# Planning, zero fills and expert weights begun inside the first stage of a two-layer token tower; class rows laid out by token

## The chip, the cores and the metric

One core of one Trainium2 chip runs the whole program in one launch. The metric is the device time in microseconds (us); the kernel before took 3514.29 us as the median of three runs (3511.49 to 3517.15). Lower is better.

## The reference, cut to what matters

Everything is float32. 64 sequences of 128 tokens, width 192, pass through two layers.

```python
h = tok_embed(x, itok)                                   # word + position + gated second embedding
h = h + attn0(layernorm(h), ...)                         # 12 heads of 64, relation tables by place
# mixture of experts: 8 experts, 2 per token
logits = z @ gate_w + gate_b ; probs = softmax(logits)
topv, topi = top_k(probs, 2)
y_e = gelu(z @ w1[e] + b1[e]) @ w2[e] + b2[e]
v = clip(z @ v_w + v_b, -3, 3)                           # feeds a forward and a backward recurrence over the 128 tokens
h = h + sum_k topv_k * y_topi_k + bk_scale * (clip(G) @ out_w + out_b)
h = h + differential_attn(layernorm(h), ...)             # 24 half heads of 8
# last layer: the first 6 tokens of each sequence ("class tokens") go through pairs of small experts,
# the other rows through one feed-forward network
patch_out = gelu(patch @ moe0_W1 + b1) @ moe0_W2 + b2
for i in range(6):
    eouts = [gelu(tok_i @ A1_W[a] + A1_b[a]) @ A2_W[c] + A2_b[c] for a, c in PAIRS[i]]
    cls_out_i = sum(eouts * top1(softmax(tok_i @ G_W[i])))
```

## The kernel before

The program is a chain of stages; each is one or more blocks, and a block ends with a barrier of all engines, to which each engine comes through a drain of its own work. A block gives each engine one instruction list written by hand; semaphores order them.

**First stage, `embed_and_attend` (to 1489 us).** 64 sequences, one a step, unrolled. TensorE (PE) projects and attends, VectorE (DVE) and ScalarE (ACT) evacuate, GpSimd (POOL) gathers embedding rows and, eight steps behind, scatters each sequence's normalised rows to their experts' places in `zslots` in HBM, two indirect DMAs a sequence (L377). DVE's routing runs in groups of four sequences; `ranked` (L690ff) adds to `slotbase`, the running end of each expert's region, and `place` (L697ff) writes `slot_ids` and releases the scatters. SyncE (SP) only issues the loads at the start. After the last step come `out_proj`, `add_proj`, the routing of the last four sequences, and the last eight sequences' scatters; DVE at last waits for all of them.

**Second stage, `experts`, first block (L1050ff, 1490 to 1604 us).** Nothing here is pipelined with another stage. SP issues: the down weights of all experts `w2` (4.6 MB); then 56 loads for the later stages (`w_vo`, `w_down`, 2 `w_sub`, 16 pieces of `w_k`, 24 pieces of `w_q`, 12 of `w_up`), many of them runs of 8 elements or single elements; then it waits for the plan and writes zeros at the end of each expert's region and into a dump region, 16 fills in all, each of the 8 region fills behind a read of `region_end` into a register; then it waits until all has landed. Meanwhile DVE clears `w_q` and `w_k`, computes the plan (which of 136 tiles of 128 rows belongs to which expert: `tile_row`, `tile_expert`, and the shifted gather rows `yrows`; L1107 to L1148, eight of these steps on one partition with 1088 elements), and the coefficients of the recurrence (`coef`, L1149 to L1159), for which PE turns `vclip`.

**Second block (L1175ff, 1604 to 2262 us).** 136 tiles in a loop of pairs. SP loads a tile of 128 rows (`zt`) and stores results (`yt`); DVE copies the tile's expert's up weights (`weights`, L1238, 128x1158) and evacuates; PE does `turn` (two transposes), `up` (24 matmul records of 128 columns) and `down` (12 records of 192 columns); ACT does the gelu. POOL has nothing to do.

**Third stage, `differential_attention` (2271 to 3147 us), fourth, `feed_forward` (3151 to 3514 us).** In the fourth, `keep_class_tokens` (L2046) copies the six class rows of each sequence, transposed, into `zc`, in the order sequence, half, token. After the last group PE runs the gates (L2186, `zc` as the weights), `cls_up` (L2203, `zc` as the moving operand, five groups) and `cls_down` (L2215); DVE and one store finish the program.

An instruction of TensorE on float32 leaves two records in the profile; counts below are of records.

## Time and profile before

| | |
|---|---|
| median of 3 runs | 3514.29 us |
| the profiled execution: its time, its span | 3515.43 us, 3513.6 us |
| mean granted TensorE clock | 0.953 |
| PE busy | 3203.7 us (91%) |
| DVE, ACT, POOL busy | 1966.8, 1535.1, 999.9 us |
| last PE record of the first stage to the first `turn` of the second stage | 1469.4 to 1607.5 us |

Times are from the span's start. The clock is a share of 2.4 GHz, so 0.50 is 1.2 GHz. A name such as PEq, DVEq or SPq is the engine's sequencer, and work under it is issue, waits, branches and drains. "idle before" an instruction is followed by what ended it.

### The profile page before, as it was taken

The page shows a single profiled execution, that of the slowest core. Times are in us where ns is not written, and L with a number is a line of the kernel's source. Part 1 is how long each engine was busy: PE and PEld are TensorE (multiplying, and loading weights), DVE is VectorE, ACT ScalarE, POOL GpSimd, SP SyncE. Part 2 cuts the span into 40 slices and gives each one's busy share as a digit, 9 for nine tenths or more (in the row PEclk, how much of TensorE's full clock was granted, in tenths as well). Part 3 has the DMA queues.
Part 4 walks back from the last instruction along what each step waited for, and adds up shares of the span by engine and source line. Part 5 has one row for each costly group of instructions (what it writes and reads, how often), then busy time and mean ns, then how long its engine had stood idle before and what let it go on. Part 6 is the DMA issues. An engine that isn't in the chain of part 4 may idle for free. (4 is left out here: it accounts for less than half of the span.)

```text
span 3513.6 us, 99107 instructions
## 1 busy us (share of the span) xinstructions
PE 3203.7 (91%) x35488; PEld 2520.3 (72%) x35489; DVE 1966.8 (56%) x6035; ACT 1535.1 (44%) x4954; POOL 999.9 (28%) x1444
## 2 busy tenths in 40 slices
PE   3999999999999999506999999769999999979999
PEld 2888888888888888406988888646666666646667
DVE  2666666666666666323444444436777777752332
ACT  1444444444444444202333333236777777742221
POOL 1223333333333332200000000036666666620000
PEclk9999999999999999758999999869999999989997
DMA  5000000000000000111111111110000000000000
GB/s 119 9 12 18 18 18 18 18 18 18 18 18 18 18 19 17 37 54 54 40 41 41 40 42 41 35 68 25 19 18 17 17 17 17 17 7 17 20 19 16
DMA packets 95207, 96.08 MB, mean 27 GB/s; under 512 B 32150, under 2 KB 87544, under 8 KB 94361
## 3 DMA queue, kind: packets, MB, share of 16 engines
q1 hardware_dynamic: 77434, 57.20, 6.0%
q0 software_dynamic: 17408, 33.94, 3.4%
q8 instruction: 238, 3.90, 0.5%
q14 instruction: 127, 1.04, 0.1%
HBM read 56.97 MB, written 33.82 MB: 26 GB/s over the span
## 5 line engine op out<-in xcount | busy, mean ns | idle before, releaser
L1214 ACT ACTIVATE hT<-bank,wb 128x128 f32<-128x128 f32 x816 | 225.8, 376 | 540.3 <-ACTq L1210 540.3
L1443 POOL DMA_INDIRECT yrow<-yslots,yrows x128 | 140.0, 1094 | 830.5 <-POOLq L1328 789.7
L1622 DVE TENSOR_REDUCE nm<-bank 128x3 f32<-128x384 f32 x512 | 260.8, 551 | 137.7 <-PE bank L1761 137.7
L1310 PE MATMUL bank<-moe_w,hT 128*128 x1632 | 301.5, 335 | 0.0
L1310 PEld LDWEIGHTS bank<-moe_w,hT 128*128 128x128 f32 x1632 | 261.5, 190 | 16.6 <-issue 0.2
L458 ACT ACTIVATE probs<-bank,nmax 128x128 f32<-128x128 f32 x768 | 269.5, 399 | 2.7 <-ACTq L455 2.3
L1499 ACT ACTIVATE ex<-bank 128x384 f32<-128x384 f32 x512 | 223.9, 495 | 76.2 <-PE bank L1773 76.2
L106 POOL TENSOR_TENSOR ln_ve<-ln_mv,consts 128x1 f32<-128x1 f32 x192 | 36.4, 190 | 770.5 <-POOLq L105 770.5
L1761 PE MATMUL bank<-ke,qp 32*128 32x384 f32 x1024 | 241.0, 545 | 8.9 <-DVE nm L1622 1.6
L1773 PE MATMUL bank<-qe,kp 32*128 32x384 f32 x1024 | 237.3, 538 | 0.8 <-ACT ex L1499 0.8
L1293 PE MATMUL bank<-zT,wb 128*128 128x128 f32 x1632 | 210.7, 279 | 3.4 <-PEq L1287 0.4
L1293 PEld LDWEIGHTS bank<-zT,wb 128*128 128x128 f32 x1632 | 193.9, 193 | 17.6 <-issue 17.5
L818 PE MATMUL bank<-yT,wqkv 128*128 128x128 f32 x1536 | 203.2, 283 | 1.7 <-PEq L809 1.7
L1477 POOL TENSOR_TENSOR rr<-ms,consts 128x12 f32<-128x12 f32 x64 | 149.0, 2328 | 162.9 <-DVE ms L1688 162.9
L818 PEld LDWEIGHTS bank<-yT,wqkv 128*128 128x128 f32 x1536 | 186.7, 194 | 10.3 <-issue 2.6
L1238 DVE COPY wb<-moe_w 128x1158 f32 x136 | 104.1, 765 | 160.8 <-issue 88.4
L458 ACT ACTIVATION_READ_ACCUMULATOR probs<-bank,nmax 128x1 f32 x768 | 184.1, 240 | 0.0
L1280 PE MATMUL bank<-consts,zt 128*128 128x128 f32 x272 | 54.1, 282 | 115.3 <-PEq L1278 114.9
L450 ACT ACTIVATE vv<-bank 128x384 f32<-128x384 f32 x128 | 55.8, 489 | 231.6 <-ACTq L449 231.6
L849 PE MATMUL bank<-ka,qa 64*128 64x128 f32 x1536 | 156.4, 280 | 0.0
L2002 ACT ACTIVATE d_hT<-bank,w_up 128x512 f32<-128x512 f32 x96 | 60.8, 684 | 212.2 <-ACTq L1999 212.2
L593 DVE TENSOR_TENSOR qr<-bank,consts 64x384 f32<-64x384 f32 x256 | 141.8, 554 | 17.4 <-DVEq L590 14.8
(322 smaller groups left out, 7465.6 us busy)
## 6 DMA issues: line engine op xcount, KB each, us to landing
zt<-zslots SPq DMA_DIRECT2D x136, 96.0 KB, 1.9
yslots<-yt SPq DMA_DIRECT2D x136, 96.0 KB, 1.6
out<-ob SPq DMA_DIRECT2D x16, 366.0 KB
moe_w<-in_moe_w SPq DMA_DIRECT2D x1, 4608.0 KB, 13.6
moe_w<-in_a SPq DMA_DIRECT2D x1, 2910.0 KB
a<-in_a SPq DMA_DIRECT2D x1, 2880.0 KB
moe_w<-in_moe_w SPq DMA_DIRECT2D x2, 1152.0 KB
zslots<-zrow,slot_ids POOLq DMA_INDIRECT x128, 2.4
```

The lines of the kernel that those rows point to most:

```text
L458: last = act.activation(probs[:, P * n:P * n + P], ps[g][:, P * k:P * k + P], ACT.Exp, bias=nmax[:, n:n + 1], accum_out=psum_[:, n:n + 1])
L593: last = v.tensor_tensor(sides(qr)[half(e), h], trio(3 + e, half(h))[:, :, 0:P], active(half(h)), ALU.mult)
L818: pe.matmul(ps[3 + 2 * which + h][:, P * k:P * k + P], wqkv[:, at + P * m:at + P * m + P], yT[:, P * h:P * h + P], start=(k == 0), stop=Fa ...
L849: pe.matmul(ps[at // 4][:, P * (at % 4):P * (at % 4) + P], sides(qa, QSTEP)[half(e), h, k, 0:P], sides(ka)[half(e), h, k], start=True, sto ...
L1214: last = act.activation(hT[p][:, P * m:P * m + P], ps[2 * p + i][:, P * k:P * k + P], ACT.Gelu_apprx_tanh, bias=wb[p][:, F + HF + m:F + HF ...
L1293: pe.matmul(ps[2 * p + i][:, P * k:P * k + P], wb[p][:, P * m:P * m + P], zT[p][:, P * i:P * i + P], start=(k == 0), stop=False, skip_grou ...
L1310: last = pe.matmul(ps[4 + p][:, 0:D], hT[p][:, P * m:P * m + P], w2[:, bass.ds(e * (MT * D) + m * D, D)], start=(m == 0), stop=(m == MT - 1))
L1477: g.tensor_tensor(rr[:], ms[:], self.c("neg_half").to_broadcast([P, H1]), ALU.pow).then_inc(S["rr_in"], 1)
L1499: act.activation(spread(x)[:, t, 3 * r:3 * r + 3], ps[2 + i][:, 0:N3].rearrange("p (n j) -> p n j", j=P), ACT.Exp).then_inc(S[f"exp{i}"], 1)
L1622: v.tensor_reduce(out=nm[x % 2][:, at:at + 3], in_=ps[i][:, 0:N3].rearrange("p (n j) -> p n j", j=P), op=ALU.max, axis=AX, negate=True).th ...
L1761: pe.matmul(ps[i][:, 0:N3], qp[x % 2][rows, P * t:P * t + P], ke[x % 2][rows, N3 * t:N3 * t + N3], start=True, stop=True).then_inc(S[f"s_p ...
L1773: pe.matmul(ps[2 + i][:, 0:N3], kp[x % 3][rows, P * t:P * t + P], qe[x % 2][rows, N3 * t:N3 * t + N3], start=True, stop=True).then_inc(S[f ...
```

## The change

- **Plan within the first stage.** A new function `tiles()` on DVE computes the plan after `place` of the last group and before `shares` and `features`. The steps on one partition are replaced by steps on all 128 partitions with 16 elements (two tiles a partition), whose results PE turns with four transposes into bank 0. `region_end` is cast just before the last `place`.
- **Fills within the first stage.** A `zeros` tile is set at the start of the stage; the eight dump fills are issued then, the eight region fills after `region_end`.
- **Expert weights within the first stage.** `w2` now lies in a tile `shared` with `wqkv`, `wproj`, `qr`, `vv`, `probs` and `probsT` of the first stage, and is loaded by SP once the last `add_proj` is done. `a2`, `qe` and `cT` of the third stage lie in it afterwards.
- **Small loads on GpSimd.** The first block of `experts` is gone. Its 56 loads and the clearing of `w_q` and `w_k` are GpSimd's list in the loop's block.
- **The rest of that block** moves to the head of the loop's block: the clip and, after the first two evacuations, the coefficients on DVE; the turning matmuls on PE, into bank 5, ahead of `turn(0)`; the warming activation on ACT. PE waits for `coef_set` before the loop.
- **Class rows by token.** `zc` is laid out half, token, sequence, so that the 64 sequences of one token are contiguous.

```diff
@@ first stage, SP, after the loads at the start
+                sp.wait_ge(S["zeros_set"], 1)
+                sp.sem_inc(S["zeros_set"], -1)
+                for e in range(E):
+                    sp.dma_start(self.zslots[DUMP + P * e:DUMP + P * e + P, :], self.zeros[:]).then_inc(S["filled"], 16)
+                sp.wait_ge(S["attended"], 1)
+                sp.sem_inc(S["attended"], -1)
+                sp.dma_start(self.shared[:], ins["moe_w2"]).then_inc(T["w2_loaded"], 16)
+                sp.wait_ge(S["counted"], 1)
+                sp.sem_inc(S["counted"], -1)
+                for e in range(E):
+                    r = sp.value_load(region_end[0:1, e:e + 1], min_val=0, max_val=E * CAP)
+                    sp.dma_start(self.zslots[bass.ds(r, P), :], self.zeros[:]).then_inc(S["filled"], 16)
+                sp.wait_ge(S["filled"], 32 * E)
@@ first stage, DVE, at the start
+                v.memset(self.zeros[:], 0.0).then_inc(S["zeros_set"], 1)
+                own(v.tensor_tensor_reduce(out=junk[:, 0:P], in0=self.c("ident"), in1=self.c("step128")[:, 0:P], scale=1.0, scalar=0.0,
+                                           op0=ALU.mult, op1=ALU.add, accum_out=t128[:, 0:1]))
+                v.tensor_scalar(t128[:, 1:2], t128[:, 0:1], float(P * P), None, ALU.add)
@@ first stage, DVE, tiles()
+                    own(v.tensor_tensor(total, self.slotbase[:], self.c("ebase"), ALU.subtract))
+                    m = qa[:, 0:E * B].rearrange("p (e k) -> p e k", k=B)
+                    own(v.tensor_tensor(m, total.unsqueeze(2).to_broadcast([P, E, B]),
+                                        self.c("step128")[:, 0:B].unsqueeze(1).to_broadcast([P, E, B]), ALU.is_gt))
+                    own(v.tensor_reduce(out=count, in_=m, op=ALU.add, axis=AX))
...
+                    v.tensor_tensor(each(sel), at, both_columns(excl), ALU.is_ge)
...
+                    v.tensor_tensor(tiles4[:, 0:2], found[:, 4:6], found[:, 0:2], ALU.add).then_inc(S["tiles_found"], 1)
...
+                    for e in range(1, E):
+                        own(v.tensor_scalar(less, self.slots[:], float(e * CAP), step[:, e:e + 1], ALU.is_ge, ALU.mult))
+                        own(v.tensor_tensor(moved, moved, less, ALU.add))
+                        if e == 2:
+                            v.wait_ge(S["tiles_ps"], 1)
+                            v.sem_inc(S["tiles_ps"], -1)
+                            v.tensor_copy(self.tile_row[:], ps[0][0:1, 0:TILES])
+                            v.tensor_copy(self.tile_expert[:], ps[0][0:1, 2 * P:2 * P + TILES])
@@ first stage, DVE, tail
                 add_proj(B - 1)
+                v.sem_inc(S["attended"], 1)
...
                 ranked()
+                v.tensor_copy(region_end[:], self.slotbase[0:1, :]).then_inc(S["counted"], 1)
                 place(B - BATCH, RING - BATCH)
+                tiles()
@@ experts, loop's block, GpSimd (the first block is removed)
+                @block.gpsimd
+                def _(pool):
+                    pool.memset(self.w_q[:], 0.0)
+                    pool.memset(self.w_k[:], 0.0).then_inc(T["pool"], 1)
...
+                    for s in range(NSUB):
+                        n, t = s // 2, s % 2
+                        at = spread_column(s)
+                        pool.dma_start(wq5[:, :, t, n // 3, HS * (n % 3):HS * (n % 3) + HS], wq1[:, :, at:at + HS]
+                                     ).then_inc(T["l1_loaded"], 16)
...
+                    pool.wait_ge(T["l1_loaded"], 16 * (2 + 2 + 16 + NSUB + 6 + MT))
@@ feed_forward
-                        zc3 = zc[0:DH, :].rearrange("p (b c i) -> p b c i", c=2, i=NCLS)
+                        zc3 = zc[0:DH, :].rearrange("p (c i b) -> p b c i", c=2, i=NCLS)
...
-                    zc3 = zc[:].rearrange("p (b c i) -> p c i b", c=2, i=NCLS)
+                    zc3 = zc[:].rearrange("p (c i b) -> p c i b", c=2, i=NCLS)
```

## Rows read from the trace of the kernel before

**Rows 1.** Windows: stretch, length, busy us PE, PEld, DVE, ACT, POOL; clock, DMA, GB/s.

```profile
1520.00:1540.00 20.00, 0.00 (x0) 0.00 (x0) 0.00 (x0) 0.00 (x0) 0.00 (x0) 0.50 0.08 5
```

**Rows 2.** SP's queue in time: start, us, line, transfer, count.

```profile
1489.70 0.33 SPq L1053 DMA_DIRECT2D moe_w<-in_moe_w  x1
...
1505.88 38.92 SPq L1069 DMA_DIRECT2D w_k<-in_wk  x16
...
1599.33 0.34 SPq L1086 DMA_DIRECT2D zslots<-zeros  x1
...
1600.91 0.34 SPq L1086 DMA_DIRECT2D zslots<-zeros  x1
```

**Rows 3.** Drains and releases at block ends: line, count, ns min/median/max, first, last start.

```profile
L185 POOLq DRAIN  x1: 13367/13367/13367, 1476.1 to 1476.1; - x1
...
L185 SPq EVENT_SEMAPHORE  x1: 17/17/17, 1489.6 to 1489.6; - x1
...
L1050 SPq EVENT_SEMAPHORE  x1: 17/17/17, 1603.7 to 1603.7; - x1
```

**Rows 4.** DVE in time: last projection added, last place, and the plan.

```profile
1454.06 0.35 DVE L628 TENSOR_TENSOR h<-h,bank 128x192 f32<-128x192 f32 x1 [2.10 <-DVEq L627]
...
1471.40 0.17 DVE L704 CAST slot_ids<-s2f 128x8 int32<-128x8 f32 x1
...
1493.94 0.17 DVE L1113 TENSOR_TENSOR t<-t 128x8 f32<-128x8 f32 x1
1494.26 0.17 DVE L1115 TENSOR_SCALAR t<-t 128x8 f32<-128x8 f32 x1
...
1495.58 0.29 DVE L1121 TENSOR_SCALAR hT<-slots,t 128x128 f32<-128x128 f32 x1
...
1501.69 0.23 DVE L1123 CAST yrows<-moved 128x128 int32<-128x128 f32 x1
```

**Rows 5.** POOL in time: the last scatter, and a gather's wait in the third stage.

```profile
1481.23 0.96 POOL L377 DMA_INDIRECT zslots<-zrow,slot_ids  x1 [0.30 <-issue]
...
2284.26 0.77 POOL L1452 TENSOR_SCALAR yrow<-yrow,mixw 128x192 f32<-128x192 f32 x1 [10.08 <-DMA yrow<-yslots,yrows]
```

**Rows 6.** DMA issues: tensors, queue, count, KB each, median us to landing.

```profile
zt<-zslots SPq DMA_DIRECT2D x136, 96.0 KB, 1.9
...
moe_w<-in_moe_w SPq DMA_DIRECT2D x1, 4608.0 KB, 13.6
```

**Rows 7.** The tile loop in time: PE; DVE's weight copy; SP's tile load.

```profile
1703.26 0.41 PE L1280 MATMUL bank<-consts,zt 128*128 128x128 f32 x2
1703.71 1.57 PE L1293 MATMUL bank<-zT,wb 128*128 128x128 f32 x12
...
1702.12 0.77 DVE L1238 COPY wb<-moe_w 128x1158 f32 x1 [0.55 <-DVEq L1237]
...
1701.29 0.34 SPq L1185 DMA_DIRECT2D zt<-zslots  x1
```

**Rows 8.** DVE operation of the third stage, POOL working beside it: ns min/median/max.

```profile
L1636 DVE TENSOR_SCALAR ex<-ex x256: 537/548/952, 2336.7 to 3129.9; 128x768 f32<-128x768 f32 x128
```

**Rows 9.** PE in time: last down of the fourth stage, then the class tokens.

```profile
3447.59 8.04 PE L2157 MATMUL bank<-w_down,d_hT 128*128 128x192 f32 x48 [1.54 <-PEq L2172]
3455.56 3.40 PE L2186 MATMUL bank<-gates_w,zc 96*64 96x2 f32 x24
3458.89 32.63 PE L2203 MATMUL bank<-zc,moe_w 96*128 96x192 f32 x120
3492.72 15.98 PE L2215 MATMUL bank<-a,hcT 128*128 128x192 f32 x84 [1.20 <-ACT hcT L2018]
```

**Rows 10.** Windows of that stretch, and one of the third stage.

```profile
3484.00:3488.00 4.00, 4.00 (x20) 4.00 (x20) 0.00 (x0) 0.94 (x3) 0.00 (x0) 0.50 0.00 0
...
3496.00:3498.00 2.00, 2.00 (x14) 2.00 (x14) 1.09 (x4) 0.00 (x0) 0.00 (x0) 1.00 0.00 0
...
2500.00:2700.00 200.00, 198.16 (x1600) 128.76 (x1596) 145.27 (x437) 143.44 (x373) 137.34 (x163) 1.00 0.06 17
```

More of the change, by code:

```diff
@@ L165, in build @@
             self.experts()
[L166 removed]
+            self.a2 = self.shared[:, 0:5 * MT * D]
             self.gates_w = sb("gates_w", [DH, 4 * NCLS])
@@ L1006, in _ @@
                 pe.sem_inc(S["rank_free"], -1)
+                pe.wait_ge(S["tiles_found"], 1)
+                pe.sem_inc(S["tiles_found"], -1)
+                for i in range(4):
+                    last = pe.transpose(ps[0][0:1, P * i:P * i + P], tiles4[:, i:i + 1], ident)
+                last.then_inc(S["tiles_ps"], 1)
     def experts(self):
@@ L1395, in differential_attention @@
             xs = spare(NSUB * HV)
+            left = 5 * MT * D
+            cT, *qe = (self.shared[:, left + 2 * N3 * i:left + 2 * N3 * (i + 1)] for i in range(3))
             cxT = spare(2 * P)[0:DH + 1]
@@ L1398, in differential_attention @@
             qp = [sb(f"qp{i}", [P, 2 * P]) for i in range(2)]
-            qe = [sb(f"qe{i}", [P, 2 * N3]) for i in range(2)]
             kp = [sb(f"kp{i}", [P, 2 * P]) for i in range(3)]
```

234 lines of the change are left out of this document (99 added, 135 removed).

## The prediction, made before the changed kernel was seen to run

> **What bounds the kernel now.** I read the page's slices first: TensorE (PE) is at nine tenths almost everywhere, but near 1490 to 1600 us every engine stands at nothing. So the times are those of PE's work, plus gaps, plus stretches where PE works at half its clock. The windows over the gap show what runs in it: nothing computes, and the DMA engines are busy 8% of the time [rows 1]. SP's queue gives the reason: this block is one list of issues. It starts at 1489.70, the 16 loads of `w_k` hold the queue for 38.9 us (2.43 us each), those of `w_q` nearly as long, and the fills come last, the eighth pair at 1600.91; two successive pairs stand 1.58 us apart [rows 2]. The plan on DVE is done long before. The ends of the blocks are read from the drains: the first stage releases its engines at 1489.6, the first block of experts at 1603.7 [rows 3]. What ended the first stage is not DVE but POOL's drain, 13.37 us from 1476.1, that is until 1489.47 [rows 3], although its last scatter was issued at 1481.23 and took 0.96 us [rows 5]. The second thing I looked for is half clock under dense work. PE's rows of the class tokens are such a place: 120 records take 32.6 us [rows 9], at a granted clock of 0.50 in a window where PE is busy all 4.00 of 4.00 us [rows 10].
>
> **The change, part by part.**
>
> *The gap.* With the first block gone, the loop's block starts at the release that now opens the block removed. Barrier to barrier that is 1603.7 - 1489.6 = 114.1 us less [rows 3], provided that nothing of what moved holds either side. All that SP, DVE and POOL issued in between is accounted for below.
>
> *The tail of the first stage, DVE.* `slot_ids` is written at 1471.40 [rows 4]. The cast of `region_end` ahead of `place` puts it, and with it the last eight scatters, the drain and the release, about 0.1 us later. After `place` DVE has the 37 steps of `tiles()` and then the seven of `shares` and `features`. Fourteen of them are the pairs over the experts: 1495.58 to 1501.69, 6.1 us with the same shapes [rows 4]. The other 30 step at most by the 0.32 us of a small waited step (1493.94 to 1494.26) [rows 4], 9.6 us, plus 1.0 us because two are 512 wide. So DVE is done by 1471.5 + 16.7 = 1488.2 at the latest, likelier near 1486, since a third of the steps wait for nothing. POOL's drain covers it to 1489.5 [rows 3]. Cost 0; with the cover gone (PE's four transposes answering late) up to 2 us. PE has been idle by then, and its four transposes lie beside the first two pairs.
>
> *The same tail, SP.* The `w2` load is issued after the last `add_proj`, at 1454.4 [rows 4]. It took 13.6 us to land [rows 6], so 1468, ahead of `region_end`, about 1 us before `slot_ids`. SP's eight region fills follow, each less than the 1.58 us of a pair [rows 2]: issued by 1483, landed by 1485, again under POOL's drain. Cost 0. If `w2` runs slower beside the scatters, the worst that a row shows for an indirect DMA beside a large load is a wait of 10.1 us [rows 5]; the first eight scatters have that much time. The last eight go out from 1472 on, when `w2` has landed. I keep 0, and up to 8 us for the range's other cases. The eight dump fills are issued behind the loads of the start, into a queue that has nothing more to do for over 1300 us: 0.
>
> *The start.* DVE gets three more instructions ahead of the conversion of the ids, for which PE and then POOL's first gather wait. A small memset, a waited reduction and a small add are two waited steps at 0.32 us [rows 4] and a bit: +0.7 us. This is on the path.
>
> *The head of the loop's block.* PE's two turning matmuls precede `turn(0)`, in the time in which the first tile travels (1.9 us [rows 6]); the gelu table load lies there too. The coefficients take DVE some five steps, 1.7 us, while PE does `up(0)`, whose first 12 records alone take more than 1.57 us at full clock [rows 7] and double at half. Cost 0; if PE did wait for `coef_set`, at most 1.7 us.
>
> *The loads on POOL.* 56 DMAs, three memsets. POOL has nothing else in the loop, which lasts about 658 us. An issue cost 0.96 us for 128 rows [rows 5], and SP's cost 2.43 us for a piece of many runs [rows 2]; so 54 to 136 us in all, hidden. But what do they do to others? Two things in the loop are tight. First, a tile load issued at 1701.29 lands after 1.9 us, at 1703.2, and the `turn` that needs it starts at 1703.26 [rows 6, 7]: no slack, on every other tile. Second, the weight copy ends at 1702.89 and the `up` that needs it starts at 1703.71 [rows 7]: 0.8 us of slack. For the transfers, the 56 carry some 1.5 MB, by the rate of `w2` [rows 6] 4.4 us of all engines. The lower bound is 0 (they fall between tile loads), the upper one 10 us: these 4.4 us in full, and 0.42 us on each of 14 tight tiles, that number being 136 us of loads over 4.84 us a tile, halved. 0.42 us is the most that a DVE operation was stretched beside POOL (952 against 537 ns) [rows 8]. Nearest is the low end, since small transfers leave the engines mostly idle (8% [rows 1]): I take +1.5 us. For the copy: that stretch of 0.42 us is under its slack of 0.8 us. Cost 0.
>
> The Trainium skill speaks against this move (SBUF — State Buffer, section "SBUF: two separate sides"): a DMA issued from GpSimd cannot write its descriptors while VectorE runs a two-port operation such as a float32 copy, and whoever comes first blocks the other. By that rule POOL's loads may wait for the weight copies, which costs nothing here, and the copies may wait for POOL. The row of 952 ns does not contradict it.
>
> *Class rows by token.* `cls_up` reads `zc` as the moving operand, one element in twelve. In the third stage PE has the full clock (1.00) [rows 10] though operands there have 96, 97 or only 32 rows, but without such a step; and the `cls_down` that follows at 3492.72, contiguous, has it again by 3496 [rows 9, 10]. The step is the difference that I find, so I expect the clock to come back a few us into `cls_up`. At full clock 12 records of 128 columns take 1.57 us [rows 7], 48 of 192 columns 8.04 us [rows 9]. By the sizes in `CLS_UP` the 120 records are 72 and 48 of these: 9.4 + 8.0 = 17.4 us. The gates stay as narrow as they are, and the clock falls at their end; 3.3 us at half clock, as long as `cls_down` took to get it back, cost 1.7 us more. So 19.1 instead of 32.6 us: 13.5 us. `cls_down` then starts warm: 84 records by the 192-column rate are 14.1 instead of 16.0 us: 1.9 us. ACT and DVE have several us of slack there. Sum 15.4 us; bounds 0 (the clock stays) and 17.1 (it never falls).
>
> The Trainium skill (TensorE: Matmul & The Clock Gate, "Why this matters for your kernels") asks only to keep TensorE busy without a break for the full clock; by that rule the layout would change nothing, and the sum would be 15.4 us smaller. The rows contradict it, as PE is busy without a break at 0.50 for 30 us.
>
> **Sum**, against the profiled execution's own 3515.4 us (span 3513.6 and 1.8 around it): -114.1 + 0.1 + 0.7 + 1.5 - 15.4 = -127.2 us, so 3388.2. That execution was 1.1 us above the median of 3514.3, so the median comes to 3387 us.
>
> **Rivals.**
> - *The step of the moving operand is not what holds the clock.* Then the class tokens stay at half clock: 3387 + 15 = 3402 us. For it: the low clock begins with the gates, which remain. Against it: the fast return in `cls_down`. Chance 0.17.
> - *POOL's loads disturb the tile loop.* If each of the 56 loads stops PE, be it by a late tile or a late weight copy, for 0.1 to 0.4 us, that is 6 to 22 us instead of 1.5: 3392 to 3408, at the middle 3400 us. For it: the tile loads have no slack. Against it: the loads are few against 136 tiles, and half of the tiles have slack. Chance 0.10.
> - *The tail takes over.* `w2`, scatters and fills share the DMA engines, and POOL's drain or the fills end up to 8 us later: 3395 us. For it: the 10.1 us gather. Against: the load is over when the last eight scatters start. Chance 0.05.
> - *Slower than before: POOL's loads outlast the loop.* The end of its block waits for all 56. They must take the loop's 658 us and the 127 us gained, 785 us, that is over 14.0 us a load; at 16 us each the kernel takes 3387 + 56 x 16 - 658 = 3625 us. The nearest rows are 0.96 and 2.43 us. Chance 0.02.
>
> The forecast has the remaining 0.66, its own range being 3379 to 3393 (bounds: class 17.1, loop 0, and on the other side coefficients, DVE's tail and a few us of loop; a run differs by 3 us). The range of the whole goes up to the first rival with 2 us: 3379 to 3404, which leaves out about 0.15. A measurement of this kernel tells 0.2%, 7 us, from no change. Only the last rival is on the other side; I give slower 0.02, no change 0.01, faster 0.97.
>
> **What the profile of the changed kernel would show.** One release near 1490 and the first `up` some 5 us later; POOL's drain still the last at that release and DVE's begun at about 1486; `w2` landed before 1470. POOL's 56 DMAs begun at about 1490 and done before 1630; a loop of 658 to 661 us with weight copies of 765 ns, a few stretched. Windows of `cls_up` at 1.00 but for its first few us, its 120 records in 19 us. What would make me wrong: those windows still at 0.50; or tile loads landing later than 2 us all along POOL's loads; or a DVE drain after POOL's.

## The result, and the profile after

The changed kernel takes 3425.1 us in the median of 4 runs (3416.2 to 3426.4), the kernel before 3514.4 us (3511.5 to 3517.2): a ratio of 0.9741, 95% interval 0.9722 to 0.9759. So it is 89 us faster where 127 were forecast, 38 us short of the 3387 us predicted and outside the range of 3379 to 3404. The profiled execution has a span of 3423.2 us, 90.4 less than the 3513.6 before.

The ends of the blocks come first, as in [rows 3]: each stretch between two releases can then be compared with its own forecast. These are the rows of the changed kernel at the first release and at the end of the tile loop.

```profile
L188 POOLq DRAIN  x1: 13605/13605/13605, 1482.8 to 1482.8; - x1
...
L188 DVEq DRAIN  x1: 17/17/17, 1492.9 to 1492.9; - x1
...
L188 SPq EVENT_SEMAPHORE  x1: 17/17/17, 1496.6 to 1496.6; - x1
...
L1123 SPq EVENT_SEMAPHORE  x1: 17/17/17, 2190.6 to 2190.6; - x1
```

There is one release where there were two. POOL's drain is still the last at it, 3.5 us behind DVE's. The loop now lasts from 1496.6 to 2190.6, 694.0 us. Before, it lasted from 1603.7 [rows 3] to 2262.4, 658.7 us:

```profile
L1175 SPq EVENT_SEMAPHORE  x1: 17/17/17, 2262.4 to 2262.4; - x1
```

All parts of the span side by side:

| part of the span | forecast | measured | how |
|---|---|---|---|
| block between the stages gone | -114.1 | -114.1 | 1489.6 to 1603.7 [rows 3] |
| first release | +0.8 | +7.0 | 1489.6 to 1496.6 |
| tile loop, release to release | +1.5 | +35.3 | 658.7 to 694.0 |
| class tokens, gates to the last `cls_down` | -15.4 | -19.9 | 53.1 us (3455.56 to 3508.70) to 33.2 us (3385.05 to 3418.26) |
| all the rest | 0 | +1.3 | difference |
| sum | -127.2 | -90.4 | |

Two windows of the changed kernel's loop, beside GpSimd's loads and after them (columns as in [rows 1]):

```profile
1505.00:1705.00 200.00, 172.27 (x1322) 151.65 (x1321) 101.62 (x240) 58.18 (x211) 128.41 (x52) 0.98 0.62 41
1750.00:1950.00 200.00, 198.81 (x1589) 179.12 (x1588) 90.68 (x294) 68.55 (x248) 0.00 (x0) 1.00 0.14 41
```

PE makes 1322 records in 200 us beside the loads and 1589 after them, at almost the same clock. At its own later rate, 1322 records are 166.4 us of work. So 33.6 of the 35.3 us are lost in these 200 us, and the DMA share there is 0.62 against 0.14. This measure (200 us, less the records of the first window at the rate of the second) is used below for each kernel and called *the loss*.

What ran there, in the stretch 1510 to 1700: GpSimd's loads, the tile loads and the weight copies, each with ns min/median/max, the first and last start, and us from issue to landing on a line of its own.

```profile
L1133 SPq DMA_DIRECT2D zt<-zslots x33: 337/342/343, 1512.9 to 1698.7; - x33
DMA to landing us min/median/max: 1.8/3.1/4.2
...
L1177 POOL DMA_DIRECT2D w_k<-in_wk x14: 3432/3448/3556, 1508.8 to 1593.1; - x14
DMA to landing us min/median/max: 8.9/10.2/11.1
...
L1182 POOL DMA_DIRECT2D w_q<-in_wq x24: 2872/2882/2892, 1596.5 to 1691.6; - x24
DMA to landing us min/median/max: 6.7/7.8/8.9
...
L1228 DVE COPY wb<-moe_w x33: 764/768/3654, 1514.3 to 1699.6; 128x1158 f32 x33
```

And what was waited for from 1505 to 1705 (engine, line, what released it, us in total, times, longest; L1284 is `turn`, L1297 is `up`):

```profile
POOL w_k L1177 <- issue: 39.2, 5, 7.9
...
POOL w_q L1182 <- issue: 28.9, 5, 6.2
...
PE bank L1284 <- PEq L1282: 19.0, 18, 2.7
...
PE bank L1297 <- PEq L1291: 6.1, 6, 2.2
```

One load of `w_k` holds GpSimd for 3.45 us and one of `w_q` for 2.88. After every few of them GpSimd stands still for up to 8 us, so the loads are not done before 1701.6 us. Meanwhile a tile load lands after 3.1 us instead of 1.9, and of the 33 weight copies 16 are stretched, to 2.43 us in the median and 3.65 at most instead of 0.77. PE waits for both, mostly at `turn`. The traces put two disturbances side by side and do not say which one costs the 35 us. The experiments do.

The class tokens, in the shapes of their operands (count, busy us, mean ns), answer to [rows 9]; the window under them answers to [rows 10].

```profile
L2226 PE MATMUL bank<-shared,hcT 128*128 128x192 f32 x60 | 10.3, 329 | 1.2 <-ACT hcT L2029 1.2
...
L2214 PE MATMUL bank<-zc,moe_w 97*128 97x128 f32 x36 | 7.0, 274 | 0.0
...
L2197 PE MATMUL bank<-gates_w,zc 96*64 96x2 f32 x24 | 1.6, 198 | 0.0
```

```profile
3388.00:3392.00 4.00, 4.00 (x26) 4.00 (x25) 1.10 (x7) 2.66 (x3) 0.00 (x0) 1.00 0.13 31
```

The gates take 1.6 us instead of 3.4, `cls_up` runs from 3386.54 to the start of `cls_down` at 3403.89 instead of from 3458.89 to 3492.72, and the clock is 1.00 all the way.

### The profile page after: what moved, and what is told of

Same layout as the page of the kernel before. It is cut to its first block and busy times, and to the rows that moved or that the text cites. A ratio compares the mean times of both kernels' runs of the same rounds, so it can differ in the third digit from the quotient of the medians.

```text
span 3423.2 us, 99102 instructions
## 1 busy us (share of the span) xinstructions
PE 3200.1 (93%) x35492; PEld 2506.7 (73%) x35493; DVE 1987.2 (58%) x6033; ACT 1536.0 (45%) x4954; POOL 1135.3 (33%) x1503
## 5 line engine op out<-in xcount | busy, mean ns | idle before, releaser
L1314 PE MATMUL bank<-shared,hT 128*128 x1632 | 301.5, 335 | 1.6 <-issue 1.0
L1314 PEld LDWEIGHTS bank<-shared,hT 128*128 128x128 f32 x1632 | 261.5, 190 | 18.8 <-issue 3.7
L485 ACT ACTIVATE shared<-bank,nmax 128x128 f32<-128x128 f32 x768 | 269.5, 398 | 3.1 <-ACTq L482 2.5
L1784 PE MATMUL bank<-shared,kp 32*128 32x384 f32 x1024 | 239.2, 542 | 0.8 <-ACT ex L1510 0.8
L1297 PE MATMUL bank<-zT,wb 128*128 128x128 f32 x1632 | 214.2, 282 | 9.4 <-PEq L1291 6.1
L1297 PEld LDWEIGHTS bank<-zT,wb 128*128 128x128 f32 x1632 | 196.3, 195 | 25.9 <-issue 25.6
L895 PE MATMUL bank<-yT,shared 128*128 128x128 f32 x1536 | 203.4, 283 | 1.7 <-PEq L886 1.7
L895 PEld LDWEIGHTS bank<-yT,shared 128*128 128x128 f32 x1536 | 186.8, 194 | 10.4 <-issue 2.8
L485 ACT ACTIVATION_READ_ACCUMULATOR shared<-bank,nmax 128x1 f32 x768 | 183.1, 238 | 0.0
L477 ACT ACTIVATE shared<-bank 128x384 f32<-128x384 f32 x128 | 55.8, 488 | 231.6 <-ACTq L476 231.6
L624 DVE TENSOR_TENSOR shared<-bank,consts 64x384 f32<-64x384 f32 x256 | 141.8, 554 | 18.0 <-DVEq L621 15.2
L929 PE MATMUL bank<-consts,shared 64*128 64x128 f32 x1536 | 149.9, 272 | 0.0
## 6 DMA issues: line engine op xcount, KB each, us to landing
shared<-in_moe_w SPq DMA_DIRECT2D x1, 4608.0 KB, 15.4
```

Source lines behind the costliest of these rows:

```text
L485: last = act.activation(probs[:, P * n:P * n + P], ps[g][:, P * k:P * k + P], ACT.Exp, bias=nmax[:, n:n + 1], accum_out=psum_[:, n:n + 1])
L895: pe.matmul(ps[3 + 2 * which + h][:, P * k:P * k + P], wqkv[:, at + P * m:at + P * m + P], yT[:, P * h:P * h + P], start=(k == 0), stop=Fa ...
L929: last = pe.matmul(ps[at // 4][:, P * (at % 4):P * (at % 4) + P], sides(qr)[half(e), h, k], self.c("ohk", half(e)), start=False, stop=True ...
L1297: pe.matmul(ps[2 * p + i][:, P * k:P * k + P], wb[p][:, P * m:P * m + P], zT[p][:, P * i:P * i + P], start=(k == 0), stop=False, skip_grou ...
L1314: last = pe.matmul(ps[4 + p][:, 0:D], hT[p][:, P * m:P * m + P], w2[:, bass.ds(e * (MT * D) + m * D, D)], start=(m == 0), stop=(m == MT - 1))
L1784: pe.matmul(ps[2 + i][:, 0:N3], kp[x % 3][rows, P * t:P * t + P], qe[x % 2][rows, N3 * t:N3 * t + N3], start=True, stop=True).then_inc(S[f ...
```

## Experiments

Unless said otherwise each is the changed kernel with one edit. "Loop" is from release to release, as above.

**1. All 56 loads by SP in the first stage.** Are the loads the cause at all?

```diff
+            self.w_q = sb("w_q", [DH + 1, 4 * P])
...
             self.embed_and_attend()
-            self.w_q = sb("w_q", [DH + 1, 4 * P])
@@ first stage, SP, ahead of the dump fills
+                sp.wait_ge(S["w_cleared"], 1)
+                for t, name in ((self.w_vo, "wvo1"), (self.w_down, "moe0_w2")):
+                    sp.dma_start(t[:], ins[name]).then_inc(T["l1_loaded"], 16)
...
@@ loop's block
-                @block.gpsimd
...
```

> The 56 small weight loads are issued by SP in the first stage, right behind the loads of the start, where SP's queue has nothing more to do for over 1300 us; GpSimd only clears w_q and w_k at the start. Everything else is as in the changed kernel. In the changed kernel the tile loop takes 694.0 us from release to release where it took 658.7 before. Theory A (GpSimd's loads beside the loop cost the 35 us, by whatever way): the loop is back at 658 to 661 us, no weight copy above 0.8 us, tile loads land after 1.9 us, and the kernel takes 3425 - 33 = 3388 to 3396 us, with a little back at the start because the loads share queues with the first word gathers (0 to 5 us). Rival B (the loop is longer because coefficients, PE's turning matmuls or the missing rest ahead of it were moved into it, not because of the loads): the loop stays at 690 us or more and the kernel at 3420 to 3430.

Measured: 3384.9 us (3384.5 to 3386.1), ratio 0.9638 (0.9622 to 0.9655), loop 1496.9 to 2153.3 = 656.4 us, copies 764/766/767 ns, landings 1.9 us, loss 0.

```profile
1505.00:1705.00 200.00, 199.11 (x1599) 180.48 (x1598) 89.75 (x289) 71.22 (x258) 0.00 (x0) 1.00 0.14 41
```

Theory A holds; loop and kernel are 2 and 3 us below its forecasts. The coefficients and turning matmuls at the head of the loop's block cost nothing: this loop is even 2.3 us shorter than the 658.7 us before. The loads brought nothing at the start that shows.

**2. Weight copy by ScalarE.**

```diff
@@ VectorE
-                            weights(2 * u + p + 2, p)
@@ ScalarE, weights() as an activation Copy
+                        gelu(1)
+                        weights(2 * u + 2, 0)
+                        gelu(0)
+                        weights(2 * u + 3, 1)
```

> GpSimd keeps all its 56 loads in the tile loop, but the copy of the expert's weights is made by ScalarE instead of VectorE. In the changed kernel that copy took 2.07 us in the median beside the loads (0.765 elsewhere), and a tile load 3.3 us (1.9 elsewhere). Theory A1 (VectorE's weight copy has to wait for GpSimd's DMA instructions; that holds the engine, then the evacuations, the stores and the next tile load): ScalarE's copies are all alike, about 1.1 us, none stretched; PE's waits for up and turn beside the loads shrink from 65 us over both queues to under 25, the loop takes 660 to 672 us and the kernel 3393 to 3405 us. GpSimd's own loads may end sooner than 205 us. Rival A2 (the DMA queues full of short pieces delay tile loads and stores by themselves): tile loads still land after 3 us or more in the median, PE's waits for turn stay at 20 us, the loop takes 680 us or more and the kernel 3412 to 3425. If ScalarE becomes tight with its extra 1.1 us per tile (2.3 + 1.1 of 4.84 us) a constant few us per 100 would show after the loads too, in the windows from 1750 us on.

Measured: 3521.5 us, ratio 1.002 (1.0009 to 1.003), loop 798.5 us. Both forecasts missed, because ScalarE's 1.20 us copies made it part of the chain of every tile: in the 200 us from 1750 on PE waits at `up` 35 times, 32.6 us in all, and makes only 1326 records. None of the copies was stretched and landings stayed at 3.3 us. The loss was 9.7 us, but in a loop that is slow enough to hide much. As a test of the two disturbances this is inconclusive. (The 2.07 us that the expectation gives for VectorE's copy are not the median of all of them from 1510 to 1700, which is 0.77.)

**3. Only 16 loads on GpSimd.** The 40 pieces of `w_q` and `w_k` are left out, here and in experiment 4. The third stage then has no queries and keys and its results are not those of the reference; the tile loop does not use them.

```diff
-                                pool.dma_start(wk5[:, c, t, g, 0:3 * HS].rearrange("p (n d) -> p n d", d=HS), wk1[:, c, t, g]
...
-                        pool.dma_start(wq5[:, :, t, n // 3, HS * (n % 3):HS * (n % 3) + HS], wq1[:, :, at:at + HS]
```

> Of GpSimd's 56 loads only 16 are left: the 40 pieces of w_q and w_k are left out, so the third stage computes with zero queries and keys. Every theory that blames the loads expects a shorter loop; this run says how much of the 35 us hangs on the pieces of many short runs. If each GpSimd DMA costs alike, 40 of 56 go: 25 of 35 us back, 3400 us. If it is the time that GpSimd's engine is in DMA instructions (16 x 3.45 + 24 x 2.88 = 124 us in the pieces against some 14 us in the rest) or the bytes' runs that fill the queues, nearly all of it goes: the loop at 659 to 664 us, the kernel at 3390 to 3397 us. If the loads are not to blame at all: 3420 or more.

Measured: 3388.7 us (3382.6 to 3390.0), ratio 0.9643 (0.9627 to 0.9659), loop 662.1 us, loss 3.5 us. The loop is as forecast for the case that nearly all hangs on the pieces. Of the 37.6 us between experiment 1 and the changed kernel (694.0 - 656.4), the pieces make 31.9 and the other 16 loads 5.7.

**4. Clearings in place of the pieces.** GpSimd is as busy, without DMA, on a tile of 128 x 3400.

```diff
+                    with pool.Fori(0, 50) as _u:
+                        pool.memset(scratch[:], 0.0).then_inc(T["pool"], 1)
```

> As the run with only 16 loads (the 40 pieces of w_q and w_k left out), but in place of the pieces GpSimd clears an unused area of 3400 numbers a partition fifty times, each a few us, so that it is as busy as with the pieces and moves no data by DMA. Theory A1 (VectorE's weight copy cannot run beside a GpSimd instruction): weight copies stretched to 2 us and more, PE waiting at up and turn, the loop 10 to 35 us longer than in the run with 16 loads alone, though tile loads are issued late rather than landing late (1.9 us from issue to landing). Rival A2 (full DMA queues): copies at 0.765 us, no difference of more than 3 us to the run with 16 loads.

Measured: 3407.7 us (3405.5 to 3409.9), ratio 0.9704 (0.9688 to 0.9721), loop 676.1 us: 14.0 us more than with 16 loads alone, loss 15.8 us. Each clearing took 3.1 us. The copies from 1510 to 1700:

```profile
L1223 DVE COPY wb<-moe_w x36: 765/767/2571, 1512.1 to 1696.5; 128x1158 f32 x36
```

So GpSimd's instruction alone, without a load of its own under way, holds VectorE's copy, and this alone costs 14 us, as Theory A1 had it. Of these 36 copies 17 are held. Two pairs in order of time:

```profile
1559.44 0.77 DVE L1223 COPY wb<-moe_w 128x1158 f32 x1 [0.55 <-DVEq L1222]
1559.72 3.36 POOL L1166 MEMSET scratch<- 128x3400 f32 x1 [0.38 <-POOLq L1168]
...
1563.45 2.93 POOL L1166 MEMSET scratch<- 128x3400 f32 x1 [0.37 <-POOLq L1168]
...
1564.53 2.47 DVE L1223 COPY wb<-moe_w 128x1158 f32 x1 [0.52 <-DVEq L1222]
```

Where the copy starts first it takes its 0.77 us, and the clearing 3.36 instead of 2.93. Where the clearing starts first, the copy ends 0.6 us behind its end. The rule of the Trainium skill (SBUF — State Buffer, "SBUF: two separate sides") that whichever of the two engines comes first keeps the other out is what these rows show.

**5. A copy that GpSimd does not hold**, as an addition with a zero that is read from a second tensor; the loads stay on GpSimd.

```diff
-                        v.tensor_copy(wb[p][:], self.w1[:, bass.ds(e * W1, W1)])...
+                        v.tensor_tensor(wb[p][:], self.w1[:, bass.ds(e * W1, W1)], self.zeros[:, 0:1].to_broadcast([P, W1]), ALU.add)...
```

> GpSimd keeps all 56 loads in the tile loop. VectorE still copies the expert's weights, but as an addition of a zero read from a second tensor, in place of a plain copy; alone this should take 1.2 to 1.35 us instead of 0.765, within the 0.8 us of slack that the copy has before the up that needs it, so that the loop without loads would stay near 4.84 us a tile. Seen so far: loads by GpSimd +35 us, fifty clearings of GpSimd without DMA +16 us in the loop (copies stretched to 2.57 us, landings at 1.9 us). Theory A (about half of the 35 us is VectorE's plain copy kept waiting by GpSimd's instruction, the rest the late landings): the copies are all alike here, landings stay at 3 us, and the loop takes 665 to 680 us, the kernel 3398 to 3412. Rival B (the additions are kept waiting too): copies still up to 3.5 us and more, the loop at 690 us or more, the kernel 3420 to 3440. Rival C (without stretched copies the late landings cost nothing): the loop at 658 to 662, the kernel 3388 to 3394.

Measured: 3433.5 us (3424.5 to 3436.0), ratio 0.976 (0.9742 to 0.9778), loop 707.1 us, loss 34.9 us.

```profile
L1228 DVE TENSOR_TENSOR wb<-moe_w,zeros x33: 1365/1366/1368, 1509.6 to 1695.8; 128x1158 f32<-128x1158 f32 x33
...
L1133 SPq DMA_DIRECT2D zt<-zslots x32: 337/342/343, 1513.5 to 1694.9; - x32
DMA to landing us min/median/max: 1.8/3.4/5.1
```

No copy is stretched, and still the whole loss is there. The size is that of Rival B, but not for its reason, and Theory A and Rival C missed: without held copies the late landings cost as much as both together. They do so beside a copy that is 0.6 us longer and has that much less slack; what they cost beside a plain copy that is never held was not run. The loop is 13.1 us longer than the changed kernel's because the longer copy slows all of it by 1.9% (1559 records instead of 1589 from 1750 to 1950).

**6. The same 56 loads in the loop, by SP**, one between each tile load and store.

```diff
+                    for t, (dst, src) in enumerate(pieces):
+                        load(t + 3, (t + 1) % 2)
+                        sp.dma_start(dst, src).then_inc(T["l1_loaded"], 16)
+                        store(t, t % 2)
```

> The same 56 loads stay in the tile loop but are issued by SP, one a tile, each between a tile load and the store of the tile before, in the first 56 tiles (271 us). GpSimd has nothing but its clearings. The pieces are the same, so their short runs travel beside the tile loads, but GpSimd gives no instruction that could hold VectorE. Each holds SP's queue for up to 2.43 us [as in the kernel before], in a gap of about 4 us. Theory A (the DMA engines, busy with short runs, delay tile loads by themselves): landings of 2.5 to 3.5 us and PE waits at turn, 5 to 20 us more than the 656 us of the loop without loads, kernel 3393 to 3408. Rival B (only GpSimd's instructions matter): copies at 0.766, landings at 1.9 to 2.2 us, the loop at 656 to 660 us and the kernel 3385 to 3391. Rival C (SP's own queue becomes late): stores and tile loads issued late by up to 2 us, the loop beyond 690 us.

Measured: 3387.9 us (3386.5 to 3390.5), ratio 0.9641 (0.9625 to 0.9657), loop 659.3 us, loss 4.5 us. The loss lies where the two large loads travel (`w_down` is issued at 1510.7; one tile then landed after 9.3 us and PE waited 6.8 us once). From 1600 to 1700 PE has no loss at all, though pieces of `w_q` travel there. Rival B holds for the pieces, so short runs as such disturb nothing. What differs is seen in the DMA queues of 1510 to 1600, first the changed kernel, then this one, then experiment 1 without any piece there (packets, MB, share of 16 engines):

```profile
q0 software_dynamic: 1412, 0.40, 51.3%
q1 hardware_dynamic: 4336, 2.96, 11.1%
```

```profile
q1 hardware_dynamic: 9755, 4.43, 18.5%
```

```profile
q1 hardware_dynamic: 5472, 3.74, 14.0%
```

Issued by GpSimd, some 14 pieces keep 16 engines busy for 51.3% of 90 us, about 50 us of one engine for each piece. Issued by SP, 15 pieces and one large load add 4.5% to the tile traffic, at most 4.3 us for each piece. A packet is not the same in both: GpSimd sends a piece of `w_k` in about 100 packets of 0.52 us each, SP in about 290, one for each of its 97 x 3 short runs. The pieces are small, but sent by GpSimd they fill the DMA engines that the tile loads also use. That a tile load lands late because it queues behind such packets fits the landings (3.1 us against 1.9) but was not followed packet by packet.

**7. Four tile buffers in place of two**, so that a tile load is issued two tiles sooner; the loads stay on GpSimd, the copy is the plain one.

```diff
-            zt = [sb(f"zt{p}", [P, D]) for p in range(2)]
+            zt = [sb(f"zt{p}", [P, D]) for p in range(4)]
@@ SP
+                            load(4 * u + j + 5, (j + 1) % 4)
+                            store(4 * u + j, j % 2)
@@ TensorE
+                            turn((j + 2) % 4)
+                            up((j + 1) % 4)
+                            down(4 * u + j, j % 2)
```

> The changed kernel with all 56 loads on GpSimd and the plain copy, but with four tile buffers in place of two, so that each tile load is issued two tiles (9.7 us) sooner and a landing of up to 5 us is never waited for. Seen: clearings alone (copies held, landings good) cost 14 us; copies never held but landings of 3.4 us cost 35 us in the stretch of the loads, with a copy that itself had little slack. Theory A (late landings at turn are most of the 35 us, held copies a smaller part hidden under them): PE's waits at turn vanish, those at up remain, the loop takes 670 to 680 us, the kernel 3402 to 3412. Rival B (held copies alone bring the 35 us; the landings are harmless): loop 690 us or more, kernel 3420 or more. Rival C (only landings): loop 658 to 664, kernel 3388 to 3394. A fourth way: stores land late too (3.2 us) and hold the copy out of PSUM; then waits for y_out appear on VectorE.

Measured: 3390.1 us (3386.2 to 3397.6), ratio 0.9647 (0.9629 to 0.9664), loop 661.9 us. By the time alone this would be rival C. The windows say otherwise:

```profile
1505.00:1705.00 200.00, 178.02 (x1409) 162.95 (x1408) 108.77 (x257) 61.70 (x224) 128.08 (x51) 0.98 0.63 43
1750.00:1950.00 200.00, 200.00 (x1663) 188.41 (x1662) 94.28 (x308) 72.01 (x262) 0.00 (x0) 1.00 0.14 43
```

```profile
PE bank L1299 <- PEq L1293: 20.8, 17, 2.5
```

The undisturbed loop has become faster, 1663 records instead of 1589. Beside the loads the loss is still 30.5 us. The waits at `turn` are gone and PE waits at `up` (L1299) instead, for held copies, which last up to 3.48 us.

**8. Four tile buffers and the addition together.**

> As the run with four tile buffers, and the weight copy is the addition that was never stretched (1.37 us). If held copies and late landings are together the whole of the loss beside GpSimd's loads, none is left here: PE's records per us from 1505 to 1705 us are the same as from 1750 to 1950 within 1%, and the loop takes 660 to 675 us (the run with this copy and two buffers lost about 8 us after the loads by the longer copy), the kernel 3390 to 3405. If something else is at work (stores landing late, GpSimd holding VectorE's other instructions), the stretch from 1505 to 1705 stays more than 5% poorer in records.

Measured: 3405.3 us (3403.5 to 3407.5), ratio 0.9688 (0.9673 to 0.9703), loop 677.1 us, loss 7.3 us.

```profile
1505.00:1705.00 200.00, 186.62 (x1505) 170.87 (x1504) 109.74 (x276) 65.68 (x239) 125.08 (x51) 1.00 0.63 46
1750.00:1950.00 200.00, 192.68 (x1562) 177.70 (x1562) 113.30 (x288) 67.91 (x246) 0.00 (x0) 1.00 0.14 40
```

The two windows differ by 3.6%, more than the 1% of "the whole of the loss" and less than the 5% of "something else at work". The loop is 2 us beyond its forecast. The four losses together:

| loss, us | copy can be held | copy cannot be held |
|---|---|---|
| two tile buffers | 33.6 | 34.9 |
| four tile buffers | 30.5 | 7.3 |

Either remedy alone leaves nearly the whole loss, and only with both together do four fifths of it go. Each disturbance therefore hides behind the other, and a single edit would have acquitted both. How the 35 us divide the table does not show, since no cell has one disturbance pure: in experiment 7 tile loads still land after 3.0 us and stores after 3.5, in a faster loop, and in the right column the copy is longer. Experiment 4 has held copies alone, 17 of 36 beside landings of 1.9 us, and they cost 14 to 16 us, less than half.

**9. Four tile buffers and the early loads of experiment 1.**

> All 56 loads issued early by SP, and four tile buffers in the tile loop. With four buffers PE made 1663 records in the 200 us from 1750 on, against 1589 to 1599 with two. Theory A (with two buffers every second turn waits a little for its tile even at a landing of 1.9 us): the loop of 656.4 us shrinks by 1598/1663 to 631 us, the kernel to 3359 us (3355 to 3363). Rival B (the richer rate was catching up of a late stretch only): loop at 650 us or more, kernel 3378 or more.

Measured: 3363.1 us (3361.8 to 3364.3), ratio 0.9569 (0.9553 to 0.9585), loop 1496.1 to 2127.3 = 631.2 us. Theory A holds for the loop to the microsecond; the kernel is 4 us above the forecast, at the upper end of its range. This version beats both kernels, by 62 us and by 151.

```profile
1505.00:1705.00 200.00, 200.00 (x1663) 188.40 (x1662) 93.89 (x303) 73.33 (x267) 0.00 (x0) 1.00 0.14 43
```

**10. The old class layout in the changed kernel, and the new one in the kernel before.**

```diff
-                        zc3 = zc[0:DH, :].rearrange("p (c i b) -> p b c i", c=2, i=NCLS)
+                        zc3 = zc[0:DH, :].rearrange("p (b c i) -> p b c i", c=2, i=NCLS)
```

> The changed kernel with the old layout of the class rows (class index innermost, one element in twelve for each read), all else as changed. Theory A (layout alone brought the class part's gain): gates, cls_up and cls_down return to 3.4, 32.6 and 16.0 us of PE, the part ahead of them unchanged, and the kernel takes 3425 + 20 = 3441 to 3449 us. Rival B (part of the gain came from elsewhere, such as a2 lying in the shared tensor): less than 15 us more, below 3440.

> The kernel before with nothing of the change but the layout of the class rows by token. Theory A (the layout gives what it gave inside the whole change, and the old first stage ends at 1489 to 1491 us in any trace): class part 34.7 us instead of 54.6, the kernel 3514.4 - 20 = 3494 (3491 to 3498), first release at 1489 to 1491. Rival B (the first stage's 6 us are spread between traces): release at 1493 or later here too. Rival C (the layout gains less here, because a2 is a tensor of its own): under 17 us.

Measured: 3445.7 us (3443.5 to 3451.0) for the old layout, 20.6 more than the changed kernel; 3496.6 us (3491.9 to 3498.7) for the new layout alone, ratio 0.9944 (0.9928 to 0.9961), 17 less than before and by the interval 14 to 25. PE's records of `cls_up` with 128 columns are at 403 ns again in the first trace and at 274 in the second. The class part, from the gates to the end of `cls_down`, is 33.2 us in the second trace as in the changed kernel (the expectation's 34.7 and 54.6 are each 1.5 us too long). The layout is the whole of the gain there.

**11. The old layout, the gates behind `cls_up`.** Do the gates or the strided rows bring the clock down?

```diff
-                    for i in range(NCLS):
-                        for c in range(2):
-                            last = pe.matmul(ps[0][0:B, 2 * i:2 * i + 2], zc3[0:DH, c, i], ...
...
                     for n in range(len(CLS_UP)):
                         cls_up(n)
+                    for i in range(NCLS):
+                        for c in range(2):
+                            last = pe.matmul(ps[0][0:B, 2 * i:2 * i + 2], zc3[0:DH, c, i], ...
```

> As the run with the old layout, and the gates' 24 narrow matmuls come after cls_up instead of ahead of it (ScalarE's exponential moved behind the gelus in step). What took the clock down: the narrow gates or the strided reads of cls_up? Theory A (the strided moving operand alone): the windows over cls_up fall to 0.50 within a few us although PE comes from dense work at 1.00, and its 120 records take 25 to 33 us. Rival B (the gates take the clock down, and strided reads only keep it down): cls_up starts at 1.00 and stays there, 16 to 20 us, and the class part is within 5 us of the changed kernel's. In both cases, time for the same records at the full clock is then visible.

Measured: 3446.9 us (3439.7 to 3449.7), `cls_up` 32.5 us although it now comes from dense work at full clock. Theory A holds for the time. The windows, both over records with 192 columns, show more than was asked:

```profile
3387.00:3391.00 4.00, 4.00 (x14) 2.46 (x13) 0.98 (x3) 0.00 (x0) 0.00 (x0) 1.00 0.05 8
3394.00:3398.00 4.00, 4.00 (x13) 3.71 (x12) 0.00 (x0) 1.25 (x3) 0.00 (x0) 0.50 0.14 46
```

In the first window the granted clock is still 1.00, and PE makes 14 records in 4 us. At 0.50, in the second, it makes 13. With the rows contiguous, in the changed kernel, it makes 14 of the same shape in 2 us, also at 1.00:

```profile
3387.00:3389.00 2.00, 2.00 (x14) 2.00 (x13) 0.48 (x3) 0.68 (x1) 0.00 (x0) 1.00 0.05 10
```

So the strided read halves PE's pace by itself, and the fall of the clock a few us later takes almost nothing more.

**12. The start.** On the kernel of experiment 1: the added instructions of VectorE behind the conversion of the ids; then also the dump fills held back to the 17th word. And on the changed kernel, `wqkv` and `wproj` in tensors of their own.

```diff
                 v.tensor_copy(ids[:], ps[7][:, 0:2 * B]).then_inc(S["ids_ready"], 1)
+                v.memset(self.zeros[:], 0.0)
+                own(v.tensor_tensor_reduce(out=junk[:, 0:P], ...))
@@ only in the second, VectorE's step
+                    if n == 16:
+                        v.sem_inc(S["zeros_set"], 1)
@@ the third
+            wqkv = sb("wqkv", [P, 3 * (F + HF)])
```

> On the kernel with all loads issued early by SP (3385 us): the clearing of zeros and the two other instructions that the change put ahead of the conversion of the ids come behind it. In nine runs of changed kernels the first copy of an id on GpSimd starts at 30.8 to 32.1 us and the first release is at 1494.7 to 1497.0, against 28.8 and 1489.6 before. Theory A (the 0.72 us of those instructions delay the first gather and nothing else): first id copy 0.7 us sooner, first release 0 to 1.5 us sooner, the kernel 3383 to 3386. Rival B (they are the whole of the 2 to 3 us at the start, and it lasts): first id copy at 28.8 to 29.3, release at 1492 to 1493, kernel 3381 to 3383. Rival C (the start is late by the landing of the loads, which these do not touch): no change at all, 3385.

> As the run with the start's three instructions behind the conversion of the ids, and SP's eight fills of the dump rows wait for the 17th word of VectorE instead of going out at 60 to 80 us. In that window the changed kernels show a DMA share of 0.21 against 0.09 and PE busy 12.77 of 20 us against 13.11. Theory A (the fills delay the first gathers): PE is busy 13.1 us there, the first release another 1 to 3 us sooner than in the run beside, kernel 3380 to 3383. Rival B (they delay nothing): equal to the run beside within 1 us.

> The changed kernel with wqkv and wproj in tensors of their own, as before, instead of inside the shared tensor. Theory A (the start loads land 2 us later because of where they go): VectorE's first instruction at 26.0 instead of 28.0 us, the first release 2 us or more sooner than 1496, the kernel 3419 to 3423. Rival B (the place does not matter): first instruction at 27.7 to 28.5, release at 1494.5 to 1497, kernel 3423 to 3427.

Measured: 3384.8, 3384.5 and 3421.5 us (the last 3417.7 to 3431.6), releases at 1496.4, 1496.4 and 1496.2. Nothing came back. The second is no clean test of the fills: in that kernel SP's early loads travel at 60 to 80 us in their place (DMA share 0.22 again). In all kernels with the new first stage VectorE's first instruction starts at 27.3 us or later. The first is the new layout in the old first stage, the second the changed kernel:

```profile
26.11 0.27 DVE L540 MEMSET zT<- 1x256 f32 x1 [26.00 <-DMA mixscale<-in_mixscale]
```

```profile
28.00 0.27 DVE L567 MEMSET zT<- 1x256 f32 x1 [27.89 <-DMA mixscale<-in_mixscale]
```

The old first stage, seen in two traces, releases at 1489.6 and 1490.9; the new one, in fifteen, at 1494.7 to 1497.0. The difference of 4 to 7 us lasts. About 2 us of it are the start loads, which land later; why they do stays open. At the end of the first sequence's step VectorE's `h<-h` in the changed kernel is 3.6 us late (98.68 instead of 95.08 us), at the 63rd 5.3 and at the last 6.4. The last 1.1 us also came in the trace with the old first stage and the new layout, so they vary between traces; the 1.7 us that the steps lose bit by bit were not traced to a cause.

## Why the prediction missed, by its steps

**The gap: right.** The block is gone and the forecast of -114.1 us stands.

**The tail of the first stage: right as to what ends it, not in its times.** POOL's drain is last, and `tiles()` with its followers takes VectorE 14.4 us from `slot_ids` (1478.14 to 1492.5), below the bound of 16.7. But all of it lies 6.7 us later than predicted from [rows 4], with `slot_ids` at 1478.14 instead of 1471.40, and `w2`, issued at 1461.12, took 15.4 us to land: 1476.5, not before 1470.

**The start: mis-sized.** The term was the three instructions alone, +0.7 us. Another 2 us came with the landing of the loads, 3.6 us are gone by the end of the first step, and the first release is 7.0 us later instead of 0.8. Moving the instructions behind the conversion gave nothing that can be measured in the time.

**The head of the loop's block: right.** Experiment 1 shows it at no cost.

**The loads on POOL: the step that failed**, with 33.8 of the 36.8 us by which the span missed its forecast. The term was +1.5 us with an upper bound of 10; it measured +35.3. The prediction had named this sign of being wrong, tile loads that land later than 2 us all along POOL's loads: they took 3.1 us. Four links of the term gave way.
- *The price of one load.* 0.96 to 2.43 us were taken from the nearest rows; GpSimd took 3.45 and 2.88 us for each of the 40 pieces and stood still for 68 us among them, so the loads last 200 us instead of 54 to 136.
- *The load on the DMA engines.* It was worked out from bytes, 4.4 us in all. In fact the share was 0.62 for 200 us, because a piece sent by GpSimd takes about 50 us of one DMA engine (experiment 6). The 8% in the gap of [rows 1] was that of loads issued by SP.
- *The held copy.* The stretch of at most 0.42 us came from [rows 8], where the operation of 952 ns had started 0.2 us behind a GpSimd instruction of 0.7 us. A copy that starts behind GpSimd's instruction waits for what is left of it (experiment 4), here up to 2.9 us beyond the copy's own time behind instructions of 2.88 and 3.45 us, and not as long as the longest wait seen elsewhere. The bound carried the wait behind a short instruction over to a list of long ones.
- *The slack.* The prediction saw that `turn` has none and the copy 0.8 us, which is right. It then priced each for a few tiles. With each disturbance beyond its slack, one in six of 200 us was lost.

The rival "POOL's loads disturb the tile loop" named both mechanisms, a late tile and a late copy, but priced them at 0.1 to 0.4 us a load, 6 to 22 us in all, with a chance of 0.10. Over 56 loads the 35.3 us are 0.63 each.

The Trainium skill's rule (SBUF — State Buffer, "SBUF: two separate sides") was cited against this move and left without a price. The trace agrees with its direction: copies waited for GpSimd, up to 3.65 us. The same section says that the DMA engines sit idle while GpSimd cannot write descriptors. The profile shows them busy, at 0.62, so here the harm reached the others' transfers too; how much of a packet's 0.52 us is waiting was not measured by itself.

**Class rows by token: right in sign and place, too small, and half of its mechanism wrong.** -19.9 us against -15.4 and a bound of -17.1. The prediction kept the narrow gates at their price and let the clock fall at their end. They became 1.8 us shorter, since their weights too are read contiguously now (1.56 us with the new layout alone too, 3.40 in each of the three traces with the old), and the clock never fell; `cls_up` gave 16.5 us instead of 13.5 and `cls_down` 1.6 instead of 1.9. The step of the moving operand is the cause, as argued, but not through the clock: it costs nearly the same at 1.00 and at 0.50 (experiment 11). That the low clock and the slow pace came together in [rows 9, 10] had been read as the one causing the other.

## What to carry to other kernels

Before a list of loads is moved to GpSimd beside a tight loop, ask what the loop does while one of them is being issued, not what its bytes are: here 40 small pieces cost 32 us, and the same pieces on SP cost nothing that can be seen. Loads that need nothing from the kernel belong in a queue that is idle early, with their tiles allocated for it. And where two disturbances end in the same wait, test both together as well as apart: each single remedy here left nearly the whole loss.

## What the hardware showed that was not expected

- A piece of 97 rows with two or three short runs holds GpSimd for 2.88 or 3.45 us, and SP for 0.72 or 0.32 us when SP issues one a tile. The 2.43 us of [rows 2] were the mean of 16 in a row, which took between 0.25 and 10.97 us, so most of that time was not the issue itself.
- A piece of 97 rows with three runs of 32 bytes takes about 50 us of one DMA engine when GpSimd issues it and at most 4.3 us when SP does.
- A GpSimd clearing of about 3 us stretches a float32 copy on VectorE from 0.77 to as much as 2.57 us; an addition of two tensors (1.37 us) was never stretched by a GpSimd DMA.
- A float32 moving operand with a step of 48 bytes halves TensorE's pace at full clock (14 records in 4 us instead of 2).
- With two tile buffers and landings of 1.9 us, the trace shows PE 99.4% busy, no wait of its own and 10 us of waits of its weight loads in 200. Four buffers still made the loop about 4% faster (656.4 to 631.2 us between experiments 1 and 9). Small gaps between records are no measure of what late data costs.
